# A graph network and a feed-forward layer, software-pipelined on one core: where the work between two edge loops is placed

## What was changed

The pieces of the group before the last (slots 19 to 22) run two a batch instead of one, in the last eight batches of the first loop; four pieces of it remain after the loop, where there were twelve. The last group's transposes come after six FFN groups (`EARLY`) instead of eight. A `count` of the search follows each pair of hidden groups (five times) and each of the first three half tiles of `f_out`; only slots 4 and 3 of the five tiles get their `f_out` before the second loop, the other three in its batches 0 to 2. Slot 4 alone is finished, scaled and normalised before the second loop; the other four are scaled and normalised at its batch 3, and its batch 4 waits for them. The hidden groups of the next five tiles move from batches 0 to 7 (two each) to batches 3 to 7 (three, three, three, three and four). The output slots in PSUM change so that slots 3 and 4 lie in the banks 5 and 4, in which the second loop's sums are formed.

```diff
--- before.py
+++ after.py
@@ -73,6 +73,7 @@
 PHASE = 20
 TURNS = ((0, 4), (4, 9), (9, 14), (14, 19), (19, 23), (23, 25))
 DIGITS = 15
+EARLY = 6
 H_BANKS = (5, 8)
 MEANS = ((0, 3 * TC), (3 * TC, NT))
 ROUNDS = 8
@@ -294,9 +295,7 @@
 
         def y_slot(c, u):
 
-            if c:
-                return PS[:, 6 + u % 2, 0:D]
-            return PS[:, (6, 7, 4, 5, 5)[u], u // 4 * D:(u // 4 + 1) * D]
+            return PS[:, 6 + u % 2 if c else (6, 7, 6, 5, 4)[u], 0:D]
 
         def sum_slot(u):
 
@@ -327,13 +326,22 @@
 
             out = []
             for g, (lo, hi) in enumerate(TURNS[:-1]):
-                if 0 <= b - safe_after(hi) <= 7 + 3 * (hi - lo):
-                    out.append((g, b - safe_after(hi)))
+                per = 2 if g == NC - 1 else 1
+                for at in range((b - safe_after(hi)) * per, (b - safe_after(hi) + 1) * per):
+                    if 0 <= at <= 7 + 3 * (hi - lo):
+                        out.append((g, at))
             return out
 
         def posts_left():
 
-            return [(NC - 1, at) for at in range(NBATCH - safe_after(TURNS[NC - 1][1]), 8 + 3 * (TURNS[NC - 1][1] - TURNS[NC - 1][0]))]
+            lo, hi = TURNS[NC - 1]
+            return [(NC - 1, at) for at in range((NBATCH - safe_after(hi)) * 2, 8 + 3 * (hi - lo))]
+
+        def hid_groups(c, at):
+
+            if c == 1:
+                return range(*((0, 0), (0, 0), (0, 0), (0, 3), (3, 6), (6, 9), (9, 12), (12, 16))[at])
+            return range(2 * at, 2 * at + 2)
 
 
         names = """x_in idx_clear idx_in watt_in vec_in f0w_in gw_in r1_in zero_set zeroed ones_set ident_set
@@ -722,9 +730,9 @@
                 act.activation(HT[:, m, half * HALF:(half + 1) * HALF], PS[:, 6 + g % 2, 0:HALF], ACT.Gelu_apprx_tanh,
                                bias=b1s[:, m:m + 1]).then_inc(s["f_kept"], 1)
 
-            def f_norm(c):
-                act.wait_ge(s["f_scaled"], c + 1)
-                for u in range(TC):
+            def f_norm(c, us, scaled):
+                act.wait_ge(s["f_scaled"], scaled)
+                for u in us:
                     at = c * TC + u
                     t = tile_at(slots(c).start + u)
                     act.activation(XN[:, ds(t, 1), :], X[:, ds(t, 1), :], ACT.Identity, bias=t1[:, at:at + 1],
@@ -739,13 +747,13 @@
             for g, at in posts_left():
                 post(g, at)
             act.wait_ge(s["f0w_in"], 48)
-            for g in range(MH):
+            for g in range(EARLY):
                 f_gelu(0, g)
             for n in range(lo, hi):
                 post_norm(NC, n)
             for r in turns(NC):
                 post_keep(*r)
-            for g in range(MH, 2 * MH):
+            for g in range(EARLY, 2 * MH):
                 f_gelu(0, g)
 
             def ffn():
@@ -764,7 +772,7 @@
                     if i < NC - 1:
                         turned(i + 1, "fx_read", "fx_ready", xts[(i + 1) % 2], (s["hid_done"], i * groups))
 
-            f_norm(0)
+            f_norm(0, (TC - 1,), 1)
 
             for b in range(NBATCH):
                 h, c, at = b % 2, b // PHASE + 1, b % PHASE
@@ -775,10 +783,9 @@
                 act.wait_ge(s["node_src_done"], b + 1)
                 act.activation(node_src[h], PS[:, 2 + h, :].rearrange("p (u e) -> p u e", u=BATCH),
                                ACT.Copy).then_inc(s["node_src_kept"], 1)
-                if c < NC:
-                    if at < MH:
-                        f_gelu(c, 2 * at)
-                        f_gelu(c, 2 * at + 1)
+                if c < NC and at < MH:
+                    for g in hid_groups(c, at):
+                        f_gelu(c, g)
                 for u in (0, 2):
                     if b >= 2:
                         landed(act, b - 2, u)
@@ -786,8 +793,10 @@
                     act.wait_ge(s["summed"], b * 2 + (u // 2 + 1))
                     act.activation(M[h][:, u:u + 2, :], PS[:, 4 + u // 2, :].rearrange("p (u c) -> p u c", u=2),
                                    ACT.Copy).then_inc(s["sums_kept"], 1)
+                if b == BATCH - 1:
+                    f_norm(0, range(TC - 1), 2)
                 if c < NC and at == PHASE - 1:
-                    f_norm(c)
+                    f_norm(c, range(TC), c + 2)
 
 
             act.preload_act_table(ACT.Sqrt)
@@ -1014,6 +1023,8 @@
                     pe.wait_ge(s["f_kept"], (c + 1) * 2 * MH)
                     if c and u >= 2:
                         pe.wait_ge(s["f_x"], c * TC + u - 1)
+                    if c == 0 and u == 0:
+                        pe.wait_ge(s["f_x"], 3)
                     pe.matmul(y_slot(c, u), ones[0:1, :], rows[0:1, B2R, :], start=True, stop=False)
                 for m in range(part * MH // 2, (part + 1) * MH // 2):
                     mm = pe.matmul(y_slot(c, u), HT[:, m, u * P:(u + 1) * P], w2s[:, m, :], start=False, stop=(m == MH - 1))
@@ -1041,22 +1052,21 @@
             for g, at in posts_left():
                 post(g, at)
             pe.wait_ge(s["f0w_in"], 48)
-            for g in range(MH):
+            for g in range(EARLY):
                 f_hid(0, g)
                 if g == 0:
                     row_of(0, 0)
             for r in turns(NC):
                 post_turn(*r)
-            for g in range(MH):
-                f_hid(0, MH + g)
-                if g in (1, 4, 7):
-                    count((1, 4, 7).index(g))
-            for n in range(2 * TC):
+            for g in range(EARLY, 2 * MH, 2):
+                f_hid(0, g)
+                f_hid(0, g + 1)
+                count((g - EARLY) // 2)
+            for at, n in enumerate((2 * TC - 2, 2 * TC - 1, 2 * TC - 4, 2 * TC - 3)):
                 f_out(0, n)
-                if n in (0, 2, 3, 5, 6):
-                    count(3 + (0, 2, 3, 5, 6).index(n))
-                if n == 7:
-                    ties_of()
+                if at < ROUNDS - MH + EARLY // 2:
+                    count(MH - EARLY // 2 + at)
+            ties_of()
 
             for b in range(NBATCH):
                 h, c, at = b % 2, b // PHASE + 1, b % PHASE
@@ -1070,15 +1080,23 @@
                     mm = pe.matmul(PS[:, 2 + h, u * P:(u + 1) * P], weight_node[h][:, u, :], same[h][:, u, :],
                                    start=True, stop=True)
                 mm.then_inc(s["node_src_done"], 1)
+                if b < TC - 2:
+                    f_out(0, 2 * (TC - 3 - b))
+                    f_out(0, 2 * (TC - 3 - b) + 1)
                 if c < NC:
                     if at < MH:
-                        f_hid(c, 2 * at)
-                        f_hid(c, 2 * at + 1)
+                        for g in hid_groups(c, at):
+                            f_hid(c, g)
                     elif at < MH + 2 * TC:
                         f_out(c, at - MH)
                 t = load_tiles(NBATCH - 1 - b)
                 pe.wait_ge(s["node_src_kept"], b + 1)
-                if at == 0 and b < NC * PHASE:
+                if b == 0:
+                    pe.wait_ge(s["f_norm"], 1)
+                    pe.wait_ge(s["f_x"], 2)
+                elif b == BATCH:
+                    pe.wait_ge(s["f_norm"], TC)
+                elif at == 0 and b < NC * PHASE:
                     pe.wait_ge(s["f_norm"], c * TC)
                 for u in range(BATCH):
                     if b >= 1 and u % 2 == 0:
@@ -1669,34 +1687,38 @@
 
             def f_tile(c, u):
                 t = tile_at(slots(c).start + u)
-                n = c * TC + u
-                v.wait_ge(s["f_y"], n + 1 if c or u != 3 else TC)
+                n, done = c * TC + u, c * TC + (u + 1 if c else TC - u)
+                v.wait_ge(s["f_y"], done)
                 v.scalar_tensor_tensor(out=X[:, ds(t, 1), :], in0=y_slot(c, u).unsqueeze(1), scalar=wm[:, ds(t, 1)],
                                        in1=X[:, ds(t, 1), :], op0=ALU.mult, op1=ALU.add).then_inc(s["f_x"], 1)
-                v.wait_ge(s["f_x"], n + 1)
+                v.wait_ge(s["f_x"], done)
                 v.bn_stats(st[:, n, :], flat(X[:, ds(t, 1), :])).then_inc(s["f_stat"], 1)
 
-            def f_scales(c):
-                a = lambda x: x[:, c * TC:(c + 1) * TC]
-                v.wait_ge(s["f_stat"], (c + 1) * TC)
-                slot_scales(c * TC, (c + 1) * TC)
-                slot_roots(c * TC, (c + 1) * TC)
+            def f_scales(lo, hi, stats_done):
+                a = lambda x: x[:, lo:hi]
+                v.wait_ge(s["f_stat"], stats_done)
+                slot_scales(lo, hi)
+                slot_roots(lo, hi)
                 v.scalar_tensor_tensor(out=a(t1), in0=a(mean), scalar=-1.0, in1=a(rstd), op0=ALU.mult,
                                        op1=ALU.mult).then_inc(s["f_scaled"], 1)
 
             v.wait_ge(s["post_x"], NT)
-            for u in range(TC):
-                f_tile(0, u)
-            f_scales(0)
+            f_tile(0, TC - 1)
+            f_scales(TC - 1, TC, 1)
+            f_tile(0, TC - 2)
 
             for b in range(NBATCH):
```

(6 more changed lines are left out.)

## The program it belongs to

```python
x = x + gat(layernorm(x), edges)            # 3125 nodes x 256, 50000 edges (+ self loops), softmax over each node's edges
xn = layernorm(x)                           # mixture of depths: only some nodes take the FFN
weights = xn @ wr + br                      # one router weight a node
_, idx = top_k(weights, 1562); sel = idx[:, :1561]
h = gelu(xn[sel] @ w1 + b1)                 # 256 -> 1024
x = x + (xn with (h @ w2 + b2) * weights[sel] put in at sel, added to xn)
xn = layernorm(x)
agg = segment_sum(edge_weight * xn[src], dst, 3125)   # "layer 1": 50000 edges
h = bn_relu(((1 + eps) * xn + agg) @ W1 + b1); h = bn_relu(h @ W2 + b2)
x = x + h                                   # then a routed FFN with two experts
```

## Baseline

| what | before |
|---|---|
| time, median of 3 runs | 1854.55 us (1848.76 to 1858.76) |
| profiled execution: time, span | 1853.04 us, 1851.3 us |
| TensorE matmul busy | 1424.7 us, 77% |
| VectorE busy | 1050.1 us, 57% |
| GpSimd busy | 1073.6 us, 58% |
| ScalarE busy | 714.5 us, 39% |
| ScalarE copy of sums to `M` (line 787) | 124.2 us busy, 520.4 us idle before it, 495.0 us of that released by the scatter's DMA |
| GpSimd scatter (line 586) | 416 issues, 647.1 us busy, 1556 ns each |

### Its profile

How to read it: one execution, slowest core, us unless ns; L and a number is a source line. 1 busy time by engine, 2 the same in 40 slices (tenths; PEclk the granted TensorE clock), 3 DMA queues, 4 the chain that set the end, 5 groups by cost and what they waited for, 6 DMA issues and landing times.

```text
span 1851.3 us, 26913 instructions
## 1 busy us (share of the span) xinstructions
PE 1424.7 (77%) x6853; PEld 1175.8 (64%) x6853; DVE 1050.1 (57%) x4193; ACT 714.5 (39%) x2070; POOL 1073.6 (58%) x865
## 2 busy tenths in 40 slices
PE   2677888798887848987887878778666727779995
PEld 2566666677676636866666666667556625668874
DVE  6666787878888756555445445545544417640116
ACT  0345666576675731422422322332322214522231
POOL 1177777777777400788888888888888860000000
PEclk9878878877787869999999999899887867869998
DMA  4444444444444300566666666666666665010002
GB/s 150 152 121 120 128 120 123 119 122 130 120 122 119 91 0 1 66 71 70 72 72 71 70 71 72 71 72 72 71 71 71 71 101 178 0 52 1 1 0 70
DMA packets 122546, 151.48 MB, mean 82 GB/s; under 512 B 19197, under 2 KB 107139, under 8 KB 122404
## 3 DMA queue, kind: packets, MB, share of 16 engines
q0 software_dynamic: 80192, 111.01, 37.3%
q1 hardware_dynamic: 42212, 38.81, 6.6%
HBM read 76.58 MB, written 73.18 MB: 81 GB/s over the span
## 4 chain that ended last, share of the span: by engine, by line
issue 30%; PE 28%; DVE 16%; DMA 15%; POOL 4%; ACT 3%; DVEq 3%; SPq 1%; POOLq 0%; ACTq 0%
DMA sum<-R,rowid 10%; PE PS L993 8%; DVE R L1462 5%; PE PS L1162 4%; PE PS L1172 4%; POOL sum L586 3%; PE PS L1098 3%; DMA ht<-htab,gat 2%; DVE ht L1588 2%; PE PS L948 1%; PE PS L1133 1%; PE PS L1007 1%; PE PS L1086 1%; POOL ht L570 1%; PE PS L1019 1%
## 5 line engine op out<-in xcount | busy, mean ns | idle before, releaser
L586 POOL DMA_INDIRECT sum<-R,rowid x416 | 647.1, 1556 | 235.5 <-issue 108.0
L570 POOL DMA_INDIRECT ht<-htab,gat x416 | 412.8, 992 | 147.9 <-issue 107.0
L1086 PE MATMUL PS<-XN,R 128*128 x832 | 243.7, 444 | 174.7 <-ACT R L776 174.7
L993 PE MATMUL PS<-ht,R 128*128 128x260 f32 x832 | 284.8, 502 | 56.0 <-DVE ht L1588 55.4
L787 ACT ACTIVATE R<-PS 128x512 f32<-128x512 f32 x208 | 124.2, 597 | 520.4 <-DMA sum<-R,rowid 495.0
L1086 PEld LDWEIGHTS PS<-XN,R 128*128 128x128 f32 x832 | 172.8, 216 | 231.0 <-issue 204.8
L1616 DVE TENSOR_TENSOR xc<-PS,key 128x512 f32<-128x512 f32 x104 | 71.9, 692 | 353.8 <-PE PS L1037 353.8
L993 PEld LDWEIGHTS PS<-ht,R 128*128 128x128 f32 x832 | 198.4, 251 | 112.6 <-DVE ht L1588 74.2
L703 ACT ACTIVATE ht<-ht 128x64 f32<-128x64 f32 x832 | 209.9, 334 | 3.4
L1462 DVE TENSOR_TENSOR R<-PS,R 128x260 f32 x416 | 177.5, 427 | 29.0 <-PE PS L993 13.5
L948 PEld LDWEIGHTS PS<-qn,R 128*128 128x128 f32 x832 | 123.7, 219 | 17.0 <-issue 9.4
(11 more groups left out here) (302 smaller groups left out, 1978.2 us busy)
## 6 DMA issues: line engine op xcount, KB each, us to landing
sum<-zero SPq DMA_DIRECT2D x26, 384.0 KB
ht<-htab,gat POOLq DMA_INDIRECT x416
sum<-R,rowid POOLq DMA_INDIRECT x416, 3.8
R<-sum SPq DMA_DIRECT2D x9, 640.0 KB, 9.6
ht<-sum SPq DMA_DIRECT2D x6, 640.0 KB, 9.5
htab<-R SPq DMA_DIRECT2D x5, 650.0 KB, 7.0
X<-in_x_dram SPq DMA_DIRECT2D x1, 3072.0 KB
out_dram<-X SPq DMA_DIRECT2D x1, 2560.0 KB
```

The lines of the kernel that those rows point to most:

```text
L570: pool.indirect_dma_start(G[j][:, u, :], None, htab, bass.IndirectOffsetOnAxis(ap=gat[j][:, u:u + 1], axis=0)).then_inc(gathered[j], 16)
L586: pool.indirect_dma_start(sum1, bass.IndirectOffsetOnAxis(ap=rowid[b % RING][:, u:u + 1], axis=0), M[b % 2][:, u, :], None, compute_op=ALU ...
L993: pe.matmul(PS[:, 4 + u, 0:MSG], edge_node[j][:, u, :], G[j][:, u, :], start=True, stop=True).then_inc(s["tile_summed"], 1)
L1086: mm = pe.matmul(sum_slot(u), node_src[h][:, u, :], XN[:, ds(t[u], 1), :], start=True, stop=True)
```

## Measured

The edit saved 1.0% of the run time.

The changed kernel took 1833.4 us (median of 4 runs, 1829.54 to 1834.06) against 1855.19 us before (1848.76 to 1858.76, 4 runs): a ratio of 0.9896, 95% interval 0.9877 to 0.9915. The two medians lie about 22 us apart, the two profiled spans 19.0 us, and the ratio stands for 19 us. Timed a second time, on another occasion, it took 1836.11 us against 1852.46 us, ratio 0.9912 (0.9884 to 0.9940), about 16 us less. The forecast was 1840 us, 1829 to 1849.

What follows compares the result with a forecast made beforehand. The prediction took GpSimd's scatters as the second edge loop's bound, so the chain up to the first scatter counts: 7 + 1.5 + 7 = 15.5 us, less about 1 us, gives 14.5 us, so 1840 us, between 1829 and 1849 us.

Steps and rivals of the forecast that it cites:

- the first scatter sets the end: Second edge loop: GpSimd's scatters are the bound, so the end moves with the first one if early batches keep pace.
- the search: Search and ties between the two edge loops, 31.7 us before: about 1.5 us is won.
- the moved pieces of the first loop: First loop's last batches and the chain behind: about 16 us off, 9 us back, net 7 us earlier.
- the start of layer 1: Between the ties and the second loop: one tile ahead and a second one's addition save about 7 us.
- ScalarE's earlier start: Behind the first loop: ScalarE can start the group's remaining transposes about 10 us earlier, part of the 16 us.
- the first transpose and its copies: Before the search: the first transpose and the wait for its copies drop out, about 4 us of the 16 us.
- two FFN groups fewer: Before the search: two FFN groups fewer stand ahead, about 2 us of the 16 us.
- The scatters held up in batches 3 to 7: Second loop: hidden groups and a wait for the other four tiles hold up scatters, a loss of about 1 us.

## Review

### Why the prediction was right, and where a term was not

The forecast was a gain of 14.5 us, to 1840 us. Measured were 1833.4 us against 1855.2 us in the first timing (22 us between the medians, 19 by the ratio) and 1836.1 us against 1852.5 us in a second one (16 us). Direction and range held, and so did two mechanisms: the first scatter sets the end, and layer 1 starts sooner with one tile ahead than with five. That the sum came so close is in part luck: the search was taken 4.2 us too small, the moved pieces of the first loop 1.5 us and the start of layer 1 0.5 us too large.

- The forecast said that the end moves with GpSimd's first scatter in layer 1, the second edge loop. This held. GpSimd issues its 416 scatters 1.86 us apart before and after; in the profiles the first one came 21.0 us earlier, and from it to the end it took 1110.7 us instead of 1108.7.
- The main cause is that layer 1 no longer waits for all five tiles: three of them get their output matmuls, and four their scaling and normalisation, inside the second loop, where GpSimd is the bound. With this part alone taken back, and the rest of the change kept, the kernel took 1848.85 us (ratio to before 0.9975) instead of 1833.4 us (0.9896), and its first scatter came at 737.4 instead of 721.6 us. With only the six half tiles of `f_out` matmuls put back in front of the loop it took 1843.02 us against 1836.11 us timed beside it. With the whole part taken back, the stretch from the ties to the first sum's matmul gets 13.8 us longer. These matmuls alone make 7.3 us of it; the other 6.5 us go with the additions, scaling and normalisation of the other tiles. The Trainium skill, "Perfetto Trace Analysis", section "Optimization Strategy", says that a kernel whose most-contended engine changes over time may gain by interleaving those regimes. These runs agree: of three tiles of TensorE work, 4.28 us each, two left a stretch that TensorE filled (busy for 31.1 of 32 us) for one in which GpSimd set the pace; the third runs while the one tile ahead is being normalised, where TensorE still waited 2.31 us.
- The step that failed is the one on the search: "VectorE's own round is nearly as long as a round with its matmuls, so about 1.5 us is won". VectorE's own round is 2.62 us; before, the eight rounds and the ties took 31.7 us, of which VectorE waited 11.3 us for counts that stood behind two or three groups of matmuls in TensorE's queue. Search and ties now take 26.0 us, 5.7 us less.
- The same step also had the wrong shape. The forecast added the search and the start of layer 1 as if each stood by itself. They do not: with the counts reordered alone in the kernel before, the search got 4.3 us shorter and the kernel not at all faster (ratio 0.9994), since the last tile still waited 4.96 us for its `f_out`. TensorE had been busy for 31.1 of 32 us of the search; that figure should have been read as the bound of the stretch. From the start of the search to the first sum's matmul it took 45.0 us before, 45.6 us with the new order alone, 46.9 us with everything except the moved output matmuls, scaling and normalisation, and 32.8 us with all.
- The moved pieces of the first loop: the forecast had 16 us off the chain behind the loop and 9 us back in the loop, since a quarter of VectorE's 12 us would be hidden. Nothing was hidden. The last eight batches got 12.9 us longer, the chain behind them 18.4 us shorter: 5.5 us net instead of 7. Inside the 18.4 us the forecast had it otherwise: about 10 us from ScalarE's earlier start, 4 us from the first transpose and its copies and 2 us from two FFN groups fewer. ScalarE's first normalisation came 18.2 us closer to the last product, and from there to the search it took 30.5 us instead of 30.7, so of the 6 us of the other two almost nothing showed; that 16 was near 18.4 is luck. With one piece a batch instead of two the loop took 12.4 us less and the chain 15.3 us more. VectorE's busy time in these batches rose from 27.8 to 39.8 us and its idle time from 8.7 to 9.5 us. Its waits for ScalarE's exponential did shrink, from 3.1 to 1.2 us, but gaps elsewhere grew by more. Why the idle time cannot take the added work, which stands behind each batch's message product, was not tested; the granted TensorE clock was lower too (0.72 against 0.81), and its share is open.
- From the ties to the first sum's matmul 7 us were forecast for having one tile ahead instead of five, and 6.5 us measured.
- The scatters held up in batches 3 to 7 were taken as 1 us. From the first scatter to the first of batch 8 it took 59.8 us before, and 60.4 and 61.6 us in two executions of the changed kernel: 0.6 and 1.8 us more. But the delays lie earlier than forecast, where the moved `f_out` matmuls are: in the first profile the fifth scatter started 2.05 us after the fourth and the ninth 2.30 us after the eighth, instead of 1.86. All 416 scatters took 1.4 and 4.2 us more than before, but 1.5 us more also in the kernel with the part taken back, so these runs do not show that the remainder is a cost of the change. The hidden groups, moved from batches 0 to 7 into batches 3 to 7, went back together with the rest of that part; what their move alone costs was not measured.

About 2.3 us of the 21.0 are no effect of the change: the changed kernel's first profile reached batch 96 of the first loop that much earlier, with the same code up to there; in its second profile it was 0.9 us.

### What to carry to other kernels

Where an engine's queue is full between two loops, shortening a dependent chain that shares the stretch may give nothing, as here (4.3 us shorter, ratio 0.9994); first take out the work that the next loop's first step does not need, and put it where another engine is the bound. Ask of each item ahead of a loop which of the loop's first steps reads it: here one tile of five sufficed for four batches. And an engine that is busy for 76% of a pipelined loop, as VectorE was in the last eight batches, may hide none of the work added to it: look at how long its gaps are and what ends them before counting on them.

### What the runs showed of the hardware

TensorE's granted clock can come out either way at the same instruction of the same kernel. In the first profile of the changed kernel TensorE was busy for 5.69 of the 8 us from 714 to 722 us, the clock stayed at 1.00 (2.4 GHz), and the first four sum matmuls took 1.99 us. In the second it was busy for 5.70 us, the clock read 0.93 there and 0.85 in the next 8 us, so part of the time was at the 1.2 GHz level, and the same matmuls took 3.56 us. With eight early groups and with one piece a batch the four took 3.33 and 3.58 us; with the `f_out` matmuls put back ahead of the loop, where TensorE's longest wait there was 0.77 us, 1.99 us. Where TensorE had waited 5.17 us just before them, as in the kernel before, they took 3.65 to 3.78 us in all three profiles. The Trainium skill, "TensorE: Matmul & The Clock Gate", Part 1, section "What's actually happening", says of a kernel's start that the number of matmuls at the low clock differs between runs of the same kernel; the two profiles show the same in the middle of one. Here the first scatter came 3.3 us behind the first sum's matmul instead of 2.6, and the fifth 2.99 us behind the fourth instead of 2.05, some 1.7 us in all: a difference of 2 to 3 us between two orders of this stretch, as that between six and eight early groups, cannot be read from one profile.

A chain of VectorE's small operations took nearly the same time for one tile as for five. The 19 operations of the scaling took 3.4 us from the first one's start to the last one's end before, on five columns (128x5), and 3.3 us in the changed kernel, on one (128x1); most of them follow each other 0.19 to 0.20 us apart in both. So having one tile ahead saved the additions, statistics and normalisations of the others, and hardly anything of the scaling.
